# A new order of the steps on each engine in a transformer block of two expert layers around attention

## What was changed

The four strings are replaced by others with the same letters in the same number for each engine. The list of steps, every instruction, its operands, buffers, banks and the count that each wait asks for stay as they are; so does the order of SyncE, which issues the loads. The order within a kind stays too. The strings of the start, of the end and in between all change:

```diff
--- before.py
+++ after.py
@@ -684,41 +684,41 @@
 
 ORDER = {
     "gpsimd": (
-        "LLLLnLLLLLsssssssfssssssnssWsssssYsWWsWsfsssssWsnWsWWsssssbsspbsbpnppbsppsbbspppysbbsppupbpspbpspbsb"
-        "upppssbfppbubpppsbsppubspbppbssppbnupbpssbpppysubbpspsppsnsssusssbuppbbyppsbspspbbppssbpppupbbpspbfp"
-        "sspbupbpsbpppsbsubpppbssppbupbpspsbspbpunbppspspbybspubpspsnspspsussysbupbbsppbppspbspbpsppbsspubbpp"
-        "fpsbpspbsubpppsbsppubbpppsbsppbubppspbssppbnpubspsspbpbypsubppsppsnuyssssssubppbbpsspbpfpbpsbpspbpsp"
-        "bsubpppsbppubbpsppsbpspbubppssbpssnpbpubppsbpppspubbsypppbsspbuppbssppssfussssussssssnsssssssyssssss"
-        "sssssssssfssssssssssssssssH"
+        "LLLLLLnLLssfLsssssssssssnssssWsWWsssssWWsfssWsnssWWYssssssnsbpbsbppspbppbssbppybpssbppupbpsspbppbusp"
+        "bssppbsppubbppspfbsppubpsbpssbpppbnupbssppbyppsbubpspsppsnsssssbyuubpppbspbpssbppsbpssbpppbubppspsbs"
+        "ppbufbpsppbpspbupbppsbssppbupbspsbppsbpunbpppsbspypsbuppbssnppssssuybupsbbppssbpsfppsbbppssbpppbubpp"
+        "ssbpsppbusbppsbppspbubppssbpspppbbuppsbspbpsnubppssbppybpusbppsppsnyussssbupbsspbpssbpppbpsbpssbfppp"
+        "ubbpppsbsppubsbppsbpspsbpubppssbpnppbubpspssbpppyubbpspspbpspbsbupspppsssssussusssfssnsssssyssssssss"
+        "ssfsssssssssssssssssssssssH"
     ),
     "tensor": (
-        "TTzBTNgGNSTTTThGhSTTTThTdhhdddhGhTTSThddddhhddTTThTGddTShhhTTddddRhdXTThddzhThTddThddghhhhdhhddddhhh"
-        "hddddhxhxhzdddkvhvvhvddhhqkhddqqvhxqxkhddwqhwqvwddhqkwhwwqdhwvqwhdqkwwhdxqqwhvwwwxgdhdqkwhddwwqqdwwh"
-        "qkhwwqhwddwqhwqkhwxwwqxhwdqhwoqhwdddwwqqhhhwwwdhhdhdwwxwkvvvwwhxqvhkddhqqdvhddkqohqhqwvwwwhdqwkhdwqq"
-        "vwghxqxwwwddkhwdwqhddqvhwqkwwhddqwwhqhwwwxqkhwxqhqhwdwqdwkwhdddwqqhwwowqhdwqdhwwhwqxwxhhhwdddhdwwwkv"
-        "vhvvwddwhqkhqqvhdxqxkhoghwqqwwdvddhwqdkhdwwqhqvwhwddqwkhwwqhxqwvwhxqwwkdhwdqqhwwddwqkwhhwdqqhwwwdqkh"
-        "dwwqhxqxwwhwoqhwwdqhwdqhwddwhwhhddwhdwwkwvvhwxvvxqkghddhddqqdvhqkhowqhvwqhwwdqdkwwhwxqqvhhwwwqxddkhw"
-        "dqqvwhwdqwwkhdwqhqwhddwwqkhwxqxhwwwqhwddqkhwddwqqhwwhoqwwdhdwqqwhhwdhwwxgxhdwwhwddwhdhdwhhhddxhxhhod"
-        "dddhhhdhhhddxhhxdddddhhhdghhhdxhxddhhhhhddhhdhddxhxdddhdhhhdddhxhhxddhhhddddhhhdxxHddddd"
+        "BTTzTNgTGTNSTTGhhTSTTThdThddhhGhTdSThdddhhTTdTTdddhGhSThTdhTTddddRhTdhXdddhzTTThhddhThhdhgdhhddhhhdd"
+        "ddhddhxhxzhdkddvvddhhvhvhkqhddqqvhxqxdkhwqhdqvwwhqwdwkhddqhqwwwvhdqkwhwdxqqvhwwxgwdhwdwqdkhwdqqwhwwd"
+        "qkhwwqhwddqwhwqkhxwxqwwhqdhwwoqhwdddwqqhwhwwhwddhhwdwhxwkwvvwxvvhqkhddhqqdvhddkqohwqhwqvhwwdqwkhdwqq"
+        "vwxwghxqdwkdwhwwqddhqvhwwdqkhwddwwqhqhwwxqkhwwxqhwqdwhwdqkddwhwqqhwwowqhddwwqdhhwqxwwxhhhwddhkwwwhdv"
+        "vvvwdwdhqkhqqvhddqkhogxqxdhwwwqvhdwdqkwhwqwhdvqwhddqwkhwdqhwwqvhwwxqkxwhdwqqhwddwwqkhwhwdqqdhwwdqwkh"
+        "wwdqhxqxhwwwoqdhwqhwwdqwhhddwdwhwhhdwwkvdwvwhvqxvxkdghhdqqdvhddkqhoqhvdwqwdwhqwwkhwwxqqvhhwxqwkhdwwd"
+        "wqqvwhdwdqkwhqwhddqwwhqdkwwhxwxqhdqwhwwqwkhdddwdqqwhhwwoqhdwwdqqwhwhhwxgwxdwhhdwdwhhwddhdwdhxhhhxdhd"
+        "doddhhhhhhddxhhxdddhhhhddddgxhhxdhhdddhdhhhdhdhhxhxdddhhhhddhhddhxhxddhhhdhdddhdxHxddddd"
     ),
     "scalar": (
-        "lCzBNNMMMPPPPPrMhhsPPPPhssPPshhPMMsshhhPPsMsPshhssPPhAAPsAAhhAAsAPPAsAhPshlPshWQPzsshhZPsPPPshWWhhsW"
-        "shsrhhWWhshssshhhsssWWhhlzsshskvhvvhsvhhsssskheeppsvehpepekpsheephslpveehppsykehpsehepuvephpseepkphs"
-        "epushevpepsehrspepkheepssupephepkshepepuhsepehpepkhseeppuhsseepplheepphyepeussshphhepephepssshhkuvvs"
-        "vhsulssvkhyephepsvephepsskephephepevehppssekhpepuepvherspepepksheesphuspesvhpeepkhpsepehsuehppeepkhp"
-        "ssuepephhepepsskhuepepephepslepshepsyhespeupheshphseehspphlskvvhvvuysshusskheepvsheppepehkpesshpepre"
-        "vspheeppkhseephsupsvhepepekhpeephspuevphsepeskpheepsuphsepeepkhphespeupehpepsskhepeephupsesshplephye"
-        "pehpespusehpshepepsshhhulykvsvhssvvsukhheerpspvshepkhespepeephpvepsshepepkheepusvphehpssepepkhepusev"
-        "pheeppsekhpeesphuphepesspkhespeeshpulpehpeekphpepsephusyhepepepssheepushpephhsepepusrhsshhhssuhshhss"
-        "sshhsshhlyhhssshhsshhssshhhsshhhsshsshhhhsssrhhsshhhsssshhssshhhshssshhhhssshhsshhsssHMM"
+        "BlCzNMMMNrPPPPMhsPhsPPhsPPPPhMMhssPhshMPPhAsshhsssPPAPAAhsAhPAAhsAhAPPPslssPPhhWshQWzPPshWhssPPZhshh"
+        "sshWhWhrhsWhhssWWssshhlhzshsskvvshshhvvsshkssheeppsvehpeespkhpeehplvepphyespkheseuphpeepvphssekpehpe"
+        "psuvhepseehssrpepuskhpepeshpepepkhsepepuhsepshepkephepephuepseslhpepeyphepussephhepshepephhshusskvvs"
+        "suvsvhlykhepeheppvsshsepekpehspehspevphseeppkhepuepveeehrppssskheeppuhepvphssepkepshepuhepephepskehs"
+        "ephupepsshepepkephsuepseepphsephepleyhpssuhepephhsephephslkhsssvvvuvhussykheeppvshepekhpeseessrppphs"
+        "vehpepkehsephspuevpehpseekpheepphupssvehpsepkepheepusheppssepkheehppeupsshepepkhepeepsuhepshlpeespph"
+        "yeshpueessppheehpphssuhhlykvvhssusvvksheephpverpshekhspepepseheppvssheepkhpepesupvhesphepekhpeespups"
+        "vhsepepkheepeshpseuhppsskephepeephlupeshpeepskhpepuyshephepesspephepesupheshphepepsshuhsssrhhhsuhshh"
+        "ssshhsshhhsssshhhhssslyshhhhsssshshhrshhsshsshhhhhsshshsssshhhhhsshhsssshhhhsssshhsssHMM"
     ),
     "vector": (
-        "nMMzgGrSUPPOPPPjOGhShPPUhPPPMMMhPPhcGhhSUPhPMMMcMhPhPPhGcPSUhhnPPcRhPXPhhcPzQhhPcPPPhgchrhhjhhchhhhc"
-        "nhhhczchkvhvvhvchhmkhmmvnhcmkhmhmvichmkimhchmvihmikhmmhivcgrjhmikhmmcihmkhimchmihmkihmnhmichmaihcmmh"
-        "hiichhnhihkvvivhcmvkhcmmhvhcmkahmmhvihmikhmmvgrjchimkhicmhmvhimkchimhmiihmkhmcmhihmikchmnmihamcihmnh"
-        "mhhciihhhickvvhvvcihmkhmmhvcmhkagrhmjmvihmckhimhmvcihmkhimhmvihcmikhmmihcmikhhmmchimkhimnhmcihamhmih"
-        "michhnichhihkvvihvvcmkgrhhmmvchmkhjmachmivmhikhmmvhhiicmkhmmvchiimkhmcmhhimkhnimhimchmkihmcmhhaiimch"
-        "mmhihhicgrjhhhicihhchhhchanhhhhcchhhhcchhchhghDDDDhhhchhhrjhhchchhchhchchhhhchchhhhchhcHcc"
+        "nMMzgGrSUOOPPPPGhjPhSUPPhMMMPPhPPchGPhhSUPPhMMMchMhPPPcGhSPUhhnPPchRPPXhhcPhQzPcPhhPPhhchgrhhhhjchcn"
+        "hhhczhhkncvvhhcvhvhmkhmmvhcmkhmhmvichmkihmchmvihmkihmmvhcigrhimjkhmmcihmkhimchmihmkihmnhmichmiahmmch"
+        "hiichhhnihkvicvvvhmkhmchmvhcmkahmhmvihmikhmmvigrchmkjihmchmvhicmkihmhmihmkihmchmihcmkihmnimhamchmihn"
+        "mhhcihhchiikhvvvvichmkhmmvhmkhagrjchmmivhmkchmihmvichmkhimhmvihmkichmmhcimkihhmmchimkhminhmihamchimh"
+        "michnhichhihkvvihmvcvkghrmhmvchmjkhmcahmvihmkihmmvhichmkihmmvichmkhimchmhnimkhimhmichimkhmmchcihamih"
+        "mmhihhigrhhccihjichhhhhhcchanhhchhhhhcchhhhchgrhchhhhjchhhchhhhcchhhhhchDDDDhchchhhhchHccc"
     ),
 }
```

## The program it belongs to

```python
def swiglu(u, w1, w2, w3):                       # hidden size 341
    h, v = u @ w1.T, u @ w2.T
    return (sigmoid(h) * h * v) @ w3.T
def ffn(x):                                      # 8 experts, the best 4 of each row are weighted, and a shared one
    gate = x @ Wg.T + routing_bias
    mask = one_hot(top_k(gate, 4)).sum(-2)
    weights = softmax(where(mask > 0, gate, -inf)) * mask
    return swiglu(x, Ws1, Ws2, Ws3) + sum(weights[..., e] * swiglu(x, W1[e], W2[e], W3[e]) for e in range(8))
def attention(x):                                # 16 heads of 64, causal
    q, k, v = split(x @ W_qkv)
    return softmax(causal(q @ k.T / 8)) @ v @ W_out
x = x + 0.5 * ffn(norm(x)); x = x + attention(norm(x)); x = x + 0.5 * ffn(norm(x))
```

## The kernel as it stood

| | |
|---|---|
| time, median of 3 runs | 653.24 us (652.94 to 653.25) |
| profiled execution: time, span | 653.24 us, 651.5 us |
| TensorE (PE) busy | 635.2 us, 97% |
| VectorE (DVE) busy | 601.3 us, 92% |
| ScalarE (ACT) busy | 564.5 us, 87% |
| GpSimd (POOL) busy | 493.1 us, 76% |

### Its profile

The page is one execution under the profiler, slowest core; times in us unless marked ns, Lnnn a source line. Parts: engine busy times, 40 slices in busy tenths (PEclk is TensorE's granted clock), DMA queues, the critical chain, the costliest instruction groups (busy, mean ns, idle before and its releaser), DMA issues.

```text
span 651.5 us, 20989 instructions
## 1 busy us (share of the span) xinstructions
PE 635.2 (97%) x7846; PEld 414.8 (64%) x7846; DVE 601.3 (92%) x1701; ACT 564.5 (87%) x1110; POOL 493.1 (76%) x589
## 2 busy tenths in 40 slices
PE   5799999999999999999999999999999999999997
PEld 3476665656666666667657566765766676765666
DVE  4799899999999999999999999999999999798887
ACT  4989997999999899999998999997999997555554
POOL 3254685888999778899967899995989997564655
PEclk9899999999999999999999999999999999999999
DMA  7900000468889267898646788792789794120000
GB/s 203 282 2 2 2 2 2 75 122 147 139 139 140 57 114 136 116 140 145 118 77 114 118 136 155 119 151 50 121 119 168 124 164 74 33 19 2 18 3 17
DMA packets 226489, 62.97 MB, mean 97 GB/s; under 512 B 213202, under 2 KB 225620, under 8 KB 226388
## 3 DMA queue, kind: packets, MB, share of 16 engines
q1 hardware_dynamic: 226388, 61.64, 54.8%
HBM read 7.87 MB, written 1.05 MB: 14 GB/s over the span
## 4 chain that ended last, share of the span: by engine, by line
PE 74%; DVE 17%; issue 4%; ACT 2%; POOL 1%; DMA 1%; SPq 0%; DVEq 0%; ACTq 0%
PE bank L1128 21%; PE bank L1130 20%; PE bank L1129 20%; PE bank L1298 6%; DVE probs L1771 6%; PE bank L1261 4%; DVE glu L1680 3%; DVE xs L1710 2%; DVE glu L1685 2%; DVE ql L1520 1%; PE bank L1163 1%; DMA vl<-in_L_ffn_Ws 1%; PE bank L1210 1%; POOL paired L1095 1%; DVE kl L1520 1%
## 5 line engine op out<-in xcount | busy, mean ns | idle before, releaser
L1091 POOL TENSOR_TENSOR glul<-glu,gluh 128x512 f16<-128x512 f32 x191 | 219.6, 1163 | 71.7 <-ACT gluh L1467 71.6
L1095 POOL TENSOR_TENSOR paired<-probs,paired 128x512 f16<-128x512 f32 x160 | 184.6, 1161 | 28.5 <-ACT paired L1492 27.1
L1446 ACT ACTIVATE glu<-bank,tanh_scale 128x512 f32<-128x512 f32 x167 | 112.4, 680 | 38.7 <-PE bank L1130 36.5
L1484 ACT ACTIVATE probs<-probs,exp_bias 128x128 f32<-128x128 f32 (+3 forms) x256 | 129.3, 553 | 3.8 <-POOL exp_bias L1103 3.4
L1771 DVE CUSTOM_DVE_ANT_0 probs<-bank,causal,score_scale 128x128 f32<-128x128 f32 (+3 forms) x256 | 127.0, 546 | 1.2 <-PE bank L1298 0.6
L1467 ACT ACTIVATE gluh<-glu 128x512 f16<-128x512 f32 x191 | 114.4, 623 | 14.0 <-DVE glu L1685 13.5
L1128 PE MATMUL bank<-w3h,gluh 128*128 128x128 f16 x708 | 124.2, 219 | 0.0
L1130 PE MATMUL bank<-w3h,glul 128*128 128x128 f16 x708 | 124.0, 219 | 0.0
L1129 PE MATMUL bank<-w3l,gluh 128*128 128x128 f16 x708 | 124.0, 219 | 0.0
L1680 DVE SCALAR_TENSOR_TENSOR glu<-glu,bank 128x512 f32<-128x512 f32 x167 | 113.6, 680 | 10.3 <-ACT glu L1446 9.9
L1685 DVE SCALAR_TENSOR_TENSOR glu<-glu,bank 128x512 f32<-128x512 f32 x167 | 114.7, 687 | 5.8
(11 more groups left out here) (236 smaller groups left out, 1609.6 us busy)
## 6 DMA issues: line engine op xcount, KB each, us to landing
pT<-paired SPq DMA_TRANSPOSE x160, 3.3
attention_raw<-in_L_attn_W_qkv SPq DMA_DIRECT2D x6, 256.0 KB, 5.2
xs<-in_L_attn_inputs SPq DMA_DIRECT2D x4, 256.0 KB, 4.5
vh<-in_L_ffn_W SPq DMA_DIRECT2D x6, 128.0 KB
pT<-in_L_ffn_W SPq DMA_DIRECT2D x6, 128.0 KB
out<-xs SPq DMA_DIRECT2D x3, 256.0 KB, 3.2
raw_more<-in_L_ffn_W SPq DMA_DIRECT2D x4, 128.0 KB
attention_raw<-in_L_attn_W_out SPq DMA_DIRECT2D x2, 256.0 KB, 6.6
```

The costliest lines, as they stand in the source:

```text
L1091: pool.tensor_tensor(glul[pair][:, :], g[:, :], gluh[pair][:, :], ALU.subtract).then_inc(glu_low)
L1095: pool.tensor_tensor(paired[n % PAIRED][:, 1, :], probs[n % PROBS][:, :], paired[n % PAIRED][:, 0, :], ALU.subtract).then_inc(probs_low)
L1446: act.activation(g[:, :], psum[b1.bank][:, :], ACT.Tanh, scale=tanh_scale[:, j:j + 1]).then_inc(tanh_made)
L1484: e = act.activation(pr[:, at:at + (qt + 1) * P], pr[:, at:at + (qt + 1) * P], ACT.Exp, bias=exp_bias[:, gp % 2, qt, head:head + 1], scale ...
```

## A guess before measuring

The prediction took TensorE to bound the kernel nearly everywhere, with VectorE close behind. From 653.2 us it took 1.3 us for the start and 0.1 us for the last tile, giving 651.8 us, range 649.0 to 653.9.

## Timing with the edit

New time over old: 1.0078, so slower.

The new order takes 658.1 us (median of 4 runs, 656.68 to 659.45), against 653.09 us before. The ratio is 1.0078, with an interval of 1.0059 to 1.0096, which is 3.9 to 6.3 us. The prediction said 651.8 us and a range up to 653.9.

A forecast was written before the change was run, and what follows sets the result against it.

The forecast's parts named there:

- TensorE's work stays the same and bounds the kernel: Nearly everywhere: TensorE busy 408.74 of 410 us (95 to 505 us) and 139.92 of 140 (505 to 645), its work unchanged.
- the long stretches count as zero, give or take 1.5 us: From 95 to 505 and 505 to 645 us: visible idle time of 1.3 us at most returns; counted as zero, ±1.5 us.
- the time is 654.4 us if TensorE waits for VectorE in the long stretch: Strongest opposing case, 95 to 505 us: VectorE has 12 us slack; added waits of 1.3 us twice over erase the gain.
- ScalarE measures the second group of weights sooner: Between 13 and 28 us: expert 2's measurement goes first, instead of after 2.46 us idle until the second native tile.
- the earlier measurement leaves a gain of 1.3 us at the start: Between 13 and 28 us: ScalarE's 2.46 us idle, less 0.7 and 0.45 us for weight tile turns, leaves 1.3 us.
- the clock dip stays: In the start, 13 to 28 us: the dip making a matmul take 0.63 us instead of 0.38 was expected to stay.
- the last hidden tile, issued earlier, gives 0.1 us: At the last tile: issued one crossed pair earlier, it gains 0.1 us, as TensorE hardly waits there.

## Review

### Why the prediction was wrong

The main cause of the slowdown: each of the twelve norms has two small scalings on VectorE (the mean times -1, the variance plus epsilon; four numbers per partition). In the new order four scalings, at three norms, meet long subtractions on GpSimd and are held up inside the instruction, so that they take 0.82 to 1.20 us each instead of 0.17 us. TensorE stops behind them for about 3.2 us in all. With those scalings moved to GpSimd at these three norms alone, the kernel took 654.78 us instead of 658.1 us, and the stops were gone. The rest, about 2 us, is lost by the new order of the start: with the new order up to about 60 us alone the kernel took 655.14 us, against 653.1 us (by the ratio 1.7 us, with an interval of 0.8 to 2.5).

The Trainium skill, in "SBUF — State Buffer", section "Who interferes with whom", says that VectorE and GpSimd share a pair of ports, which the first to issue holds for its whole instruction while the other is blocked. On VectorE it names copies and `tensor_scalar` within SBUF, in the modes that use both pairs of ports, and instructions with two inputs in SBUF, these against a GpSimd instruction that reads SBUF. The traces agree in which instructions are held up: `tensor_scalar` within SBUF (1.20 us instead of 0.16 us) and `tensor_tensor` with two SBUF inputs (the router's L1647, 1.14 us instead of 0.18 us at 544 us). The long products of VectorE with one input in PSUM (L1680) stayed at 0.67 to 0.69 us, all 167 of them. In one point they differ from "the whole instruction": a scaling that the new order starts at 300.46 us, with 0.16 us of a subtraction's record left, took its usual 0.18 us.

Point by point:

- That TensorE's work stays the same and bounds the kernel was right: 635.9 us busy against 635.2 us.
- That the long stretches count as zero, give or take 1.5 us, is the step that failed, and most of the loss comes from it. It took the instructions' durations as fixed and asked only in what order they stand. What moved was a duration: VectorE was busy 4.8 us longer with the same instructions, and TensorE lost about 3.2 us behind the scalings of three norms. The trace of before had the warning, since there too one such scaling took 1.17 us at 311 us and TensorE waited 0.44 us behind it; the prediction did not look for the slowest instruction of a kind.
- That the time is 654.4 us if TensorE waits for VectorE in the long stretch named the right engines and the right place, but by no mechanism and too small: it was priced as the old idle time of 1.3 us twice over, and not by what can hold VectorE up.
- That ScalarE measures the second group of weights sooner, ahead of the second f32 hidden tile, was right: in the new order the measurement starts at 12.77 us instead of 16.08 us, and TensorE gathers the maxima at 21.07 us instead of 23.73 us.
- That the earlier measurement leaves a gain of 1.3 us at the start failed too. It counted 2.46 us of ScalarE's idle time as time that TensorE gets back. The early gather did not become early scales: TensorE spreads the maxima only behind two hidden tiles and one more turned weight, and VectorE reads them at 27.49 us, where it was 26.66 us before. TensorE's waits for other engines ahead of 40 us (not for loads) add up to 2.1 + 1.1 + 0.8 + 0.7 + 0.4 = 5.1 us, against 2.8 + 0.4 + 0.2 + 0.2 = 3.6 us. The bank wait of 2.8 us became 2.1 us, and new waits took more than its place. TensorE's whole idle time in the first 60 us grew by less, from 11.5 to 12.5 us, and by 0.2 us more up to 95 us; that is inside the interval of 0.8 to 2.5 us, but does not fill its middle. Which single step of the start loses the time stays open: with the new start and its second spread moved up behind one hidden tile, one wait of 0.75 us vanished, another of 0.89 us appeared, and the kernel took 655.44 us.
- That the clock dip stays was right in these profiles: the mean granted clock from 21 to 26 us is 0.66 in both, part of it at 2.4 GHz and part at 1.2 GHz. It fell after TensorE had stood idle for 2.8 us (before) and 2.1 + 1.1 us (new order), and was back at 2.4 GHz ahead of 26 us. In the profile with the new order at the start alone it is 0.50 in the same five microseconds, all of them at 1.2 GHz. The loss of the start is not only that: two executions of that kernel with a mean clock of 0.997 of full speed took 653.91 and 654.89 us, where the kernel before took 652.35 us at the same mean clock.
- That the last hidden tile, issued earlier, gives 0.1 us was not seen: from 600 to 645 us TensorE's records leave 0.06 us idle before and none after, so next to nothing was there to save, and 0.1 us is far below the spread of the runs.

What would have caught the collisions: the longest instance of each small VectorE instruction beside its median, and GpSimd's timeline beside it.

### What to carry to other kernels

When a change only reorders, durations are not constants. Look in the trace for small VectorE instructions within SBUF whose longest instance is far above the median, and see whether GpSimd is in a long instruction at that time. Where VectorE has little slack, do such scalings on the engine that needs their result, but move only those that stop the engine that bounds the kernel: three moved norms brought 3.3 us back here, while moving all twelve cost the kernel before 1.1 us. Placing them ahead of GpSimd's long work is another way, which no run tried. An event that is made ready earlier is no gain by itself: here the maxima were gathered 2.7 us sooner and the scales were read 0.8 us later, as their consumers stood later in the order.

### What the runs showed of the hardware that was not expected

- A collision is fixed by the order, not by chance in one run. In the profile with the old start and the new order behind it, 2.8 us later on the clock, the same two instructions took 1.10 and 1.20 us, against 1.09 and 1.20 us.
- A collision need not cost anything. In the router at 543 us of the new order three instructions took 2.4 us longer than usual (0.81, 1.14 and 1.43 us instead of 0.42, 0.18 and 0.42), with no wait of TensorE behind them. VectorE is busy 126.0 of 140 us in that stretch, against 397.0 of 410 us in the one ahead of it:

```profile
543.14 0.81 DVE L1645 TENSOR_TENSOR xn<-gate 128x256 f32<-128x256 f32 x1
543.88 1.14 DVE L1647 TENSOR_TENSOR shifted<-gate,top 128x32 f32<-128x32 f32 x1
544.95 1.43 DVE L1651 TENSOR_TENSOR xn<-xn,earlier 128x256 f32<-128x256 f32 x1
```

- The granted clock at the start differs from run to run. Windows of the kernel before and of the kernel with the new order up to 60 us alone, in this order:

```profile
21.00:29.00 8.00, 7.25 (x33) 3.37 (x32) 5.46 (x16) 7.21 (x20) 1.52 (x5) 0.79 1.02 313
```

```profile
21.00:29.00 8.00, 6.82 (x23) 3.11 (x24) 5.37 (x13) 5.68 (x15) 1.60 (x4) 0.58 1.04 318
```

The kernel before itself spread over 651.27 to 654.82 us in 21 runs, with a mean clock from 0.994 (653.55 us and more) to 1.0. Over all its executions in the two rounds of experiments the median is 653.97 us at 0.994 (10) and 652.35 us at 0.997 (16), 1.6 us less. A difference of 1 us needs medians of many runs here, and single profiles mislead: the profiled run of the new order was 0.9 us faster than its median.
